# Self-attention of a fused layer: scores in 32-row tiles of TensorE, probabilities turned by VectorE in 32x32 blocks, out-projection in split fp32r, values two tiles behind

### What is the reference?

```python
q, k, v = (split_heads(layernorm(x) @ W.T) for W in (Wq, Wk, Wv))    # (64, 16, 32, 32)
q, k = _rope(q), _rope(k)
scores = jnp.einsum('bhqd,bhkd->bhqk', q, k) / math.sqrt(dk)
scores = jnp.where(causal[None, None], scores, -jnp.inf)
attn = jax.nn.softmax(scores, axis=-1)
ctx = jnp.einsum('bhqk,bhkd->bqhd', attn, v).reshape(B, S, D)
x = x + ctx @ Wo.T
# for the feed-forward that follows:
wq = jnp.clip(jnp.round(w / scale), -1.0, 1.0) * scale               # scale: mean of |w|
```

### What was edited?

- Scores: `qbd` and its copies go. A score product is one matmul per head and group of four sequences with 32 rows of queries and of keys, four row tiles side by side, giving 128x128 products of which the four diagonal 32x32 blocks are read. ScalarE copies those to `pr` in four strips, and GpSimd adds the mask.
- Probabilities: VectorE turns them in 32x32 blocks in place of TensorE and ScalarE's copy.
- Out-projection: fp32 becomes 12 fp32r matmuls (high by high, high by low, low by high). ScalarE copies all four strips of the values and rounds them; GpSimd makes the low part. The weights are split once at the start; they are loaded into `wraw`, so the first ternary weights are loaded only after that.
- Order: softmax starts in the next tile (n-1) and values and out-projection run for tile n-2. VectorE makes `wneg` of tile n ahead of the rotary products, and `wt` after the softmax. After tile 15 the softmax of tile 15 and the values and out-projections of tiles 14 and 15 are left.

Removed helpers (`probs_turn`, `out_wait`, the copies of `qbd`) are not repeated here.

```diff
+    wo = sb("self_wo", [P, 2, DC, D], F32R)
...
+    wo_raw = wraw[:].rearrange("p u i n -> p (u i n)")[:, 0:DC * D]
...
+        V, XT = ps[:, 0, :], ps[:, 7, :]
...
         AV = ps[:, 3:7, :].rearrange("p b (g h q) -> p b g h q", g=G, h=4)
-        KTB, YB, SB = ps[:, 2, :], ps[:, 4, :], ps[:, 5, :]
-        PT, V = ps[:, 7, :], ps[:, 1, :]
...
+                sp.wait_ge(wl_s, 4)
                 load(0)
...
+                def mask_scores(n):
+                    pool.wait_ge(sc_cp, n + 1)
+                    pool.tensor_tensor(pr[:], pr[:], ts[:, 3 * SD // 2:].rearrange("p (a k) -> p a k", a=1).to_broadcast([P, SH, LQ]),
+                                       ALU.add).then_inc(add_s, 1)
...
+                def values_low(n):
+                    pool.wait_ge(oh_s, n + 1)
+                    pool.tensor_tensor(ot[:, 1, :, :].rearrange("p g q -> p (g q)"), of[:].rearrange("p g b q -> p (g b q)"),
+                                       ot[:, 0, :, :].rearrange("p g q -> p (g q)").bitcast(F32), ALU.subtract).then_inc(ol_s, 1)
...
+                        one = not (isinstance(p, int) and n < 1)
+                        two = not (isinstance(p, int) and n < 2)
                         if not (isinstance(p, int) and n == TILES - 1):
                             rsqrt(n + 1)
+                        if one:
+                            mask_scores(n - 1)
+                        add_rope(n, 0)
+                        add_rope(n, 1)
+                        if one:
+                            scale_probs(n - 1)
+                        if two:
+                            values_low(n - 2)
...
                 def softmax_front(n):
-                    dve.wait_ge(sc_done, n + 1)
...
+                    dve.wait_ge(add_s, n + 1)
                     dve.tensor_reduce(mx[:], pr[:], AX.X, ALU.max).then_inc(sub_s, 1)
                     dve.wait_ge(sub_s, 2 * n + 1)
-                    dve.tensor_tensor(pr[:], pr[:], mx[:].rearrange("p (a b) -> p a b", b=1).to_broadcast([P, G * TB, LQ]),
+                    dve.tensor_tensor(pr[:], pr[:], mx[:].rearrange("p (a b) -> p a b", b=1).to_broadcast([P, SH, LQ]),
...
+                def turn_probs(n):
+                    dve.wait_ge(pr_s, n + 1)
+                    after(dve, av_done, n)
+                    dve.transpose(pt[:].rearrange("p g q -> p (g q)"), pr[:].rearrange("p a k -> p (a k)")).then_inc(pt_s, 1)
...
-                        back = not (isinstance(p, int) and n == 0)
-                        if back:
-                            softmax_back(n - 1)
-                        rope(n, 0)
+                        one = not (isinstance(p, int) and n < 1)
+                        two = not (isinstance(p, int) and n < 2)
                         if more:
                             norm_stats(n + 1)
-                        rope(n, 1)
+                        after(dve, wt_s, n)
+                        negatives(n, u, 16 * p + 16)
                         if more:
                             norm(n + 1, 1 - u)
-                        if back:
-                            values(n - 1)
-                        queries(n)
+                        rope(n, 0)
+                        if one:
+                            softmax_front(n - 1)
+                        rope(n, 1)
+                        if one:
+                            softmax_back(n - 1)
+                        ternary(n, u)
+                        if one:
+                            turn_probs(n - 1)
                         if more:
                             low_tokens(n + 1)
-                        ternary(p, u, n)
-                        if back:
-                            residual(n - 1)
-                        softmax_front(n)
+                        if two:
+                            residual(n - 2)
...
+                dve.wait_ge(wh_s, 4)
+                dve.tensor_tensor(wo[:, 1].rearrange("p c n -> p (c n)"), wo_raw,
+                                  wo[:, 0].rearrange("p c n -> p (c n)").bitcast(F32), ALU.subtract).then_inc(wl_s, 1)
                 dve.wait_ge(t_in, 16)
...
                 pair(0)
-                with dve.Fori(1, PAIRS - 1) as p:
...
+                softmax_front(TILES - 1)
...
-                values(TILES - 1)
+                turn_probs(TILES - 1)
+                residual(TILES - 2)
                 residual(TILES - 1)
...
+                def scores(n):
+                    act.wait_ge(sc_done, n + 1)
+                    after(act, pt_s, n)
+                    for b in range(TB):
+                        r = slice(32 * b, 32 * b + 32)
+                        last = act.copy(pr[r, :, :].rearrange("p (g h) k -> p g h k", g=G), SB[r, :, :, b, :])
+                    last.then_inc(sc_cp, 1)
+                def exps(n):
+                    act.wait_ge(sub_s, 2 * n + 2)
+                    act.activation(pr[:], pr[:], ACT.Exp, scale=SSCALE).then_inc(exp_s, 1)
                 def values(n):
                     act.wait_ge(av_done, n + 1)
+                    after(act, ol_s, n)
+                    for h in range(4):
+                        r = slice(32 * h, 32 * h + 32)
+                        last = act.copy(of[r, :, :, :], AV[r, :, :, h, :].rearrange("p b g q -> p g b q"))
+                    last.then_inc(of_s, 1)
+                    act.wait_ge(of_s, n + 1)
                     after(act, y_done, n)
...
+                    act.copy(ot[:, 0, :, :].rearrange("p g q -> p (g q)"), of[:].rearrange("p g b q -> p (g b q)")).then_inc(oh_s, 1)
...
-                        back = not (isinstance(p, int) and n == 0)
-                        if back:
-                            probs(n - 1)
+                        one = not (isinstance(p, int) and n < 1)
+                        two = not (isinstance(p, int) and n < 2)
+                        if one:
+                            scores(n - 1)
+                            exps(n - 1)
+                        if two:
+                            values(n - 2)
                         act.wait_ge(v_done, n + 1)
-                        after(act, av_done, n - 1)
                         act.copy(vb[:, u, :], V).then_inc(v_cp, 1)
-                        if back:
-                            values(n - 1)
                         act.wait_ge(qt_done, n + 1)
                         after(act, sc_done, n)
-                        for h in (2, 3):
-                            r = slice(32 * h, 32 * h + 32)
-                            last = act.copy(qbd[r, :, 32 * h:32 * h + 32], QT[r, :].rearrange("p (a q) -> p a q", q=LQ))
-                        last.then_inc(qbd_a, 1)
+                        act.copy(qt[:].rearrange("p g q -> p (g q)"), QT).then_inc(qt_cp, 1)
                         act.wait_ge(kt_done, n + 1)
                         act.copy(kt[:].rearrange("p g q -> p (g q)"), KTB).then_inc(kt_cp, 1)
                         if not (isinstance(p, int) and n == TILES - 1):
                             tokens(n + 1)
-                        act.wait_ge(sub_s, 2 * n + 2)
-                        act.activation(pr[:], pr[:], ACT.Exp, scale=SSCALE).then_inc(exp_s, 1)
...
+                act.wait_ge(o_in, 16)
+                act.copy(wo[:, 0].rearrange("p c n -> p (c n)"), wo_raw).then_inc(wh_s, 1)
...
-                probs(TILES - 1)
+                scores(TILES - 1)
+                exps(TILES - 1)
+                values(TILES - 2)
                 values(TILES - 1)
...
+                def score_product(n):
+                    pe.wait_ge(qt_cp, n + 1)
+                    pe.wait_ge(kt_cp, n + 1)
+                    after(pe, of_s, n - 1)
+                    after(pe, sc_cp, n)
+                    for g in range(G):
+                        for h in range(4):
+                            r = slice(32 * h, 32 * h + 32)
+                            last = pe.matmul(ps[:, 3 + h, g * P:(g + 1) * P], qt[r, g, :], kt[r, g, :], start=True, stop=True)
+                    last.then_inc(sc_done, 1)
+                def out_product(n, free):
+                    if isinstance(n, int) and n == 0:
+                        pe.wait_ge(wl_s, 4)
+                    pe.wait_ge(oh_s, n + 1)
+                    pe.wait_ge(*free)
+                    for i, (a, b) in enumerate(((0, 0), (0, 1), (1, 0))):
+                        if a:
+                            pe.wait_ge(ol_s, n + 1)
+                        for g in range(G):
+                            last = pe.matmul(YB, ot[:, a, g, :], wo[:, b, g, :], start=(i + g == 0), stop=(i == 2 and g == G - 1))
+                    last.then_inc(y_done, 1)
...
+                        two = not (isinstance(p, int) and n < 2)
...
-                            after(pe, qk_read, 2 * n - 1 + i)
...
-                            after(pe, v_cp if i == 0 else kt_cp, n)
+                            after(pe, (qt_cp, kt_cp)[i], n)
                             project(QK[:, i, :], i, first=start).then_inc(qk_done, 1)
-                        if back:
```

(179 more changed lines are left out.)

13 lines of the change are left out of this document (removed).

### What does the profiler show before the change?

How to read it: one execution, slowest core, us unless ns; L and a number is a source line. 1 busy time by engine, 2 the same in 40 slices (tenths; PEclk the granted TensorE clock), 3 DMA queues, 4 the chain that set the end, 5 groups by cost and what they waited for, 6 DMA issues and landing times. The chain is left out here.

```text
span 1435.5 us, 25482 instructions
## 1 busy us (share of the span) xinstructions
PE 1351.9 (94%) x8112; PEld 1076.7 (75%) x8130; DVE 985.4 (69%) x2728; ACT 730.6 (51%) x1601; POOL 569.2 (40%) x496
## 2 busy tenths in 40 slices
PE   7899978999999999999999997899999997799997
PEld 6688857888888889898988885677777775344443
DVE  6633326777777777777777772777777774788885
ACT  3444436666666666666666661322222221566664
POOL 1023325555555555556465651221212221344442
PEclk9999989999999999999999999899999998899999
DMA  7525454444434343444444420611111010000000
GB/s 247 183 118 234 191 209 149 131 142 126 145 119 143 126 144 120 141 132 138 127 132 141 129 90 35 282 45 44 44 44 40 29 41 1 0 23 22 22 22 30
DMA packets 95621, 153.59 MB, mean 107 GB/s; under 512 B 9169, under 2 KB 67409, under 8 KB 93521
## 3 DMA queue, kind: packets, MB, share of 16 engines
q1 hardware_dynamic: 95568, 152.92, 31.7%
HBM read 119.33 MB, written 33.55 MB: 107 GB/s over the span
## 5 line engine op out<-in xcount | busy, mean ns | idle before, releaser
L641 POOL TENSOR_TENSOR pr<-pr,rinv 128x1024 f32<-128x1024 f32 x64 | 121.3, 1895 | 273.6 <-ACT dist L806 265.6
L948 PE MATMUL ps<-wvo,yt 128*128 128x512 f32 x768 | 208.8, 409 | 1.6 <-DVE yt L701 1.6
L798 ACT ACTIVATE pr<-pr,nb 128x256 f32<-128x256 f32 x256 | 127.3, 498 | 122.6 <-DVE nb L721 122.6
L948 PEld LDWEIGHTS ps<-wvo,yt 128*128 128x128 f32 x768 | 144.5, 188 | 33.7 <-DVE yt L701 2.0
L1341 PE MATMUL s_ps<-self_wqkv,s_xnt 128*128 128x512 f32 x576 | 145.6, 407 | 2.1 <-ACT s_xnt L1278 1.4
L879 PE MATMUL ps<-cx,wkvc 128*128 128x257 f32 x512 | 123.9, 384 | 8.7 <-PEq L170 8.7
L1341 PEld LDWEIGHTS s_ps<-self_wqkv,s_xnt 128*128 128x128 f32 x576 | 108.8, 194 | 26.5 <-ACT self_wqkv L1318 1.8
L902 PE MATMUL ps<-kvt,qn 128*128 128x256 f32 x768 | 128.1, 289 | 0.0
L692 DVE TENSOR_TENSOR pt<-ps,pt 128x512 fp32r<-128x512 f32 x128 | 88.3, 691 | 53.0 <-ACT pt L825 51.0
L939 PE MATMUL ps<-pt,kvr 128*128 128x512 f32 x384 | 111.7, 425 | 0.4 <-ACT pt L825 0.2
L879 PEld LDWEIGHTS ps<-cx,wkvc 128*128 128x128 f32 x512 | 93.7, 192 | 20.2 <-issue 8.9
(11 more groups left out here) (206 smaller groups left out, 3207.1 us busy)
## 6 DMA issues: line engine op xcount, KB each, us to landing
cx<-in_ctxT SPq DMA_DIRECT2D x64, 514.0 KB, 3.3
qn_d<-qn_st SPq DMA_DIRECT2D x8, 2048.0 KB, 6.3
qn_l<-qn_d SPq DMA_DIRECT2D x128, 128.0 KB, 2.6
qr_l<-qr_d SPq DMA_DIRECT2D x128, 128.0 KB, 2.9
wch<-in_Wffn SPq DMA_DIRECT2D x64, 192.0 KB, 2.8
wraw<-in_Wffn SPq DMA_DIRECT2D x16, 768.0 KB, 4.6
qr_d<-ln_buf SPq DMA_DIRECT2D x16, 512.0 KB, 4.7
ln_buf<-in_x SPq DMA_DIRECT2D x16, 256.0 KB, 4.4
```

What stands on the lines that cost most here:

```text
L641: pool.tensor_tensor(pr[:, u], pr[:, u], rinv[:, u, :].rearrange("p (a b) -> p a b", b=1).to_broadcast([P, 4, LM]), ALU.mult).then_inc(pr_ ...
L798: act.activation(pr[:, u, g, :], pr[:, u, g, :], ACT.Exp, bias=nb[:, u, g:g + 1], scale=XSCALE, accum_out=rsum[:, u, g:g + 1])
L948: last = pe.matmul(CB, yt[:, ty, b, k, :], wvo[:, a, head(k), :], start=(k + i == 0), stop=(k == H - 1 and i == 2))
```

### How fast was the old version?

| what | value |
|---|---|
| time, median of 3 | 1439.35 us (1437.55 to 1441.95) |
| the profiled execution | 1437.35 us, span 1435.5 us |
| busy over the whole span | PE 94%, PEld 75%, DVE 69%, ACT 51%, POOL 40% |
| 1100 to 1160 us (steady tiles), busy | PE 59.84 us of 60, DVE 46.09, ACT 18.78, POOL 12.99, granted clock 1.00 |
| first projection of tile 0 | 902.73 us |
| last residual of tile 15 | 1219.70 us |

### Faster or slower?

New time over old: 0.9709, so faster.

The changed kernel takes 1398.45 us (1397.61 to 1399.4, four runs) against 1439.2 us before: ratio 0.9709, 95% interval 0.9692 to 0.9727, 41 us less. The profiled execution has a span of 1397.4 us.

What follows compares the result with a forecast made beforehand. The prediction took TensorE to bound the steady tiles: 46 us gained over 14 tiles, less 10 us at the start and 4 us at the end, makes 32 us and 1407 us, with a range of 1390 to 1426 us.

Steps and rivals of the forecast that it cites:

- TensorE bounds the steady tiles: Steady tiles: TensorE, busy 59.84 of 60 us, sets the 18.67 us period until another engine or the new chain binds.
- The rival: Steady tiles: longer chain and fixed orders hold TensorE over 3 us per tile, period near 18.7, 1450 us; slower given 0.04.
- The scores save 2.6 us a tile: Score products per tile: from 3.8 us of TensorE to 1.17 us in row tiles, saving 2.6 us.
- The out-projection saves 1.1 us a tile: Out-projection per tile: from 4.2 us to 3.0 us as 12 fp32r matmuls of 0.25 us, saving 1.1 us.
- The groups overlap: TensorE's groups per tile: slight overlap lets 3.3 us of 4.1 us saved come through, giving a period of about 15.4 us.
- VectorE falls to near 12 us a tile: VectorE per tile: loses about 3.4 us of copies and mask, gains a 0.7 us turn, from 14.3 us to near 12.
- ScalarE and GpSimd stayed under 10 us: ScalarE and GpSimd per tile: their busy time rises but stays under 10 us.
- The start gives back 10 us: Kernel start: first ternary comparison now precedes the first rotary product, and its load is issued later still; 10 us charged.
- The end gives back 4 us: After tile 15: the four strips, mask and low part come on a serial chain, costing 4 us.
- The sum was 32 us: Whole kernel: 46 us gained over 14 steady tiles minus 14 us given back at start and end, 32 us.

### Why was the prediction right, and where its terms were off?

The prediction was 1407 us, and 1398.45 were measured. The main cause of the gain is that TensorE, busy without a gap before and after, has 3.55 us less to do in each tile of the self-attention: one tile follows the other after 15.12 us instead of 18.67. Two thirds of it is the form of the scores. With the score products alone put back from 32-row tiles with 128 moving columns to full 128-row products with 32, the changed kernel took 1444.9 us instead of 1398.45, more than the 1439.2 us of the kernel before. One tile then followed the other after 17.35 us instead of 15.12, 31 us over 14 tiles; the rest went into the first two tiles and stretches at a lower clock. With the out-projection alone in plain fp32 it took 1407.18 us, 0.60 us more a tile. The last 0.7 us are the turned probabilities, which left TensorE, and a shorter way to the out-projection; no run puts these back alone.

- TensorE bounds the steady tiles: right. It was busy 59.84 of 60 us before and 60.00 of 60 after. With both the scores and the out-projection in their old forms on the new order, the kernel took 1460.18 us, 21 more than the kernel before. Its tiles followed each other after 17.97 us at full clock and 18.77 us in the mean, as the granted clock fell in every second one. So without the new forms the new order brought no gain, and it lost time at the start and the end. The rival, that the longer chain through four engines keeps the period near 18.7 us, did not come.
- The scores save 2.6 us a tile: nearly right. Putting them back lengthened the period by 2.23 us. The price of the new form, taken from the values' products of the same shape, was exact: 1.17 us. The Trainium skill, page "TensorE: Matmul & The Clock Gate", section "Measured speedup vs the span model", gives four packed products of 32 rows 3.07 times the speed of the same work unpacked; the trace agrees: 16 fp32 products of 32 rows and 128 columns took 1.11 us from start to start, and four of 128 rows and 512 columns, which move as many columns, 3.53.
- The out-projection saves 1.1 us a tile: this term was mis-sized, and measured 0.60. Its old price, 4.2 us, and the 3.8 us of the old scores are busy times of two groups that were interleaved and overlapped: 8.0 us together, while the trace before has 7.03 us from the start of the one to the end of the other. In one row the same four fp32 products take 3.53 us and the old scores 3.49, and the twelve fp32r matmuls 2.99.
- The groups overlap, so 3.3 us of a sum of 4.1 come through and the period is 15.4 us: near, in part by luck. The sum was too large and the deduction of 0.8 us made up for more than that; 3.55 us came through. The period is 15.12 us and the steady tiles gave 49.9 us instead of 46.
- VectorE falls to near 12 us a tile: wrong. It is busy 14.06 us, hardly less than the 14.3 before, though its copies left. ScalarE and GpSimd stayed under 10 us as forecast, at 7.9 us each. The instructions that stayed became slower beside GpSimd: the ternary one from 746 to 1480 ns, three times a tile, the subtraction of the maximum from 691 to 1272 ns. That this step was wrong cost the forecast nothing, which is luck: TensorE was still 1 us longer. With four of the twelve out-projection matmuls left out, TensorE had nearly 1 us less to do and the period fell by only 0.16 us, as another VectorE instruction now ran beside GpSimd and took 1519 ns instead of 541. With GpSimd's part of that work gone too, the period was 14.18 us.
- The start gives back 10 us, as VectorE waits for its first ternary weights ahead of the rotary products: nearly right, 8.8 us by the start of tile 1's projections. What was left out is that tile 1 has no values and no out-projection: it took 13.8 us instead of 20.3, which gives 6.5 us back. Moving the ternary weights behind the rotary products in tile 0 brought tile 1 forward by 6.9 us relative to tile 0, so the wait was the cause of the loss there; yet the kernel took 1397.13 us, 1.3 less, as the next tiles gave most of it back.
- The end gives back 4 us: too little, 6.9 us. Two out-projections now stand there, 5.49 and 4.36 us long, at a granted clock of 0.50 (1165 to 1170 us) and 0.68 (1175 to 1180), where a steady one is 3.06; before there was one, 5.97 us long, also at a lowered clock.

The sum was 32 us, and 40.7 us were measured in the self-attention of the two traces: 3.9 us more from the steady tiles, 6.5 us from the emptier tile 1 and 1.2 us less lost up to tile 1, against 2.9 us more lost at the end; together 8.7 us. The measured time lies in the range of 1390 to 1426 us.

### What carries over to other kernels?

Where TensorE has no idle time, the price of each product form, from start to start of the groups, is the price of the change; read it where the products stand in one row, not from groups that are interleaved with others. Work moved from VectorE to GpSimd is not free for VectorE: add the lengthened instructions before calling VectorE's time slack, and look which instructions of the two engines run at the same time, as a shift of 0.7 us between them was worth 1 us here. A delay taken out of the first tiles of a pipeline has to be followed some tiles on before it is counted.

### What did the runs show of the hardware?

Several of VectorE's instructions on SBUF operands and GpSimd's lengthened each other. VectorE's ternary `scalar_tensor_tensor` on 128x512 took 746 ns with GpSimd idle and 1480 ns beside it; GpSimd's scaling of the probabilities went from 1052 to 1473 ns and its power on one column from 552 to 754. With GpSimd's 1.74 us instruction taken out, VectorE's fell to 1133 ns. A `tensor_scalar` on one 128x512 fp32 operand took 541 ns by itself and 1519 beside GpSimd's addition of the mask. The rotary products, which read one operand from PSUM, stayed beside the same addition (673 and 684 ns), and so did the `tensor_reduce` that sums the probabilities, beside another addition of GpSimd (685 and 670 ns). The Trainium skill, page "SBUF — State Buffer", section "Who interferes with whom", names the port pair that VectorE's second input shares with GpSimd and says that it is an exclusive lock; the traces agree that work of the two is drawn out, as three ternary instructions lasted 4.29 us beside GpSimd and 2.08 before. Whether one always waits for the whole instruction of the other was not tested.

One fp32 product with 128 rows and 32 moving columns costs about 0.22 us of TensorE (3.49 / 16), and one of 32 rows and 128 columns, four side by side, 0.07 us (1.11 / 16), though the second form moves four times the columns.

TensorE's granted clock also fell while it was never idle. With scores and out-projection in their old forms it was busy 225.00 of 225 us (975 to 1200), the clock was 0.95 in the mean, and in every second tile 24 matmuls took near 7.4 us instead of 5.82. The kernel before, busy 19.96 of 20 us, kept 1.00 in the same tiles. What makes the difference is not shown.
